# Longer lead of the picks, weights split by ScalarE and VectorE, low halves of the normalized features made by VectorE

**Profiler page.** One profiled execution on the slowest core, in us unless ns is written; L12 is line 12 of the kernel. 1 busy time (PEld: TensorE's weight loads), 2 busy tenths in 40 slices (PEclk: granted clock), 3 DMA queues, 4 the chain that ended last, 5 costly groups with the idle time before them and its releaser, 6 DMA issues.

```text
span 1193.1 us, 22042 instructions
## 1 busy us (share of the span) xinstructions
PE 1095.3 (92%) x8124; PEld 787.4 (66%) x8124; DVE 967.0 (81%) x1063; ACT 375.9 (32%) x439; POOL 404.9 (34%) x202
## 2 busy tenths in 40 slices
PE   5578898988989889989999999999999999999998
PEld 5576786877868665446656656656656656656677
DVE  8977787697876726999899899889889989989860
ACT  4401223122231222133233333333333333333364
POOL 3653022020120201044444344344334334334465
PEclk8698999999999999999999999999999999999999
DMA  8354444354443331200020020020020020010000
GB/s 291 88 94 107 124 114 117 107 124 125 109 121 89 91 104 36 88 27 27 18 80 26 18 79 26 18 79 26 18 79 26 18 79 26 18 62 26 1 36 18
DMA packets 115294, 82.34 MB, mean 69 GB/s; under 512 B 69616, under 2 KB 102512, under 8 KB 115248
## 3 DMA queue, kind: packets, MB, share of 16 engines
q1 hardware_dynamic: 77616, 51.00, 16.6%
q10 hardware_dynamic: 37104, 28.84, 7.5%
q0 software_dynamic: 528, 1.84, 0.5%
HBM read 52.30 MB, written 12.58 MB: 54 GB/s over the span
## 4 chain that ended last, share of the span: by engine, by line
PE 74%; DVE 11%; issue 9%; POOL 2%; DMA 2%; DVEq 1%; ACT 1%; ACTq 0%; POOLq 0%
PE ps L961 21%; PE ps L813 18%; PE ps L976 8%; PE ps L978 8%; PE ps L977 8%; PE ps L837 4%; PE ps L856 4%; DVE region L533 2%; PE ps L887 2%; PE ps L876 2%; DVE region L568 1%; DMA region<-in_adj 1%; DVE region L525 1%; DVE region L547 1%; POOL region L325 1%
## 5 line engine op out<-in xcount | busy, mean ns | idle before, releaser
L360 POOL TENSOR_TENSOR region<-region 128x1024 f16<-128x1024 f32 x128 | 292.1, 2285 | 433.2 <-ACT region L772 433.1
L976 PE MATMUL ps<-v_hi,region 128*128 (+1 forms) x1024 | 282.5, 276 | 17.2 <-DVE region L580 17.2
L813 PE MATMUL ps<-region 128*128 128x256 fp8e4 (+1 forms) x2304 | 247.1, 273 | 51.4 <-DMA region<-region 22.3
L978 PE MATMUL ps<-v_hi,region 128*128 (+1 forms) x1024 | 282.2, 276 | 0.0
L977 PE MATMUL ps<-v_lo,region 128*128 (+1 forms) x1024 | 281.5, 275 | 0.0
L961 PE MATMUL ps<-region,kT_hi 128*128 (+1 forms) x1024 | 265.6, 381 | 4.4 <-DVE region L533 4.4
L771 ACT ACTIVATE region<-region 128x1024 f16 (+1 forms) x128 | 135.2, 1056 | 425.8 <-DVE region L568 416.5
L813 PEld LDWEIGHTS ps<-region 128*128 128x128 f16 x2304 | 216.3, 103 | 80.2 <-issue 43.5
L547 DVE TENSOR_TENSOR region<-region 128x1024 f32<-128x1024 f32 x112 | 193.5, 1728 | 22.4 <-DVE region L533 20.0
L533 DVE SCALAR_TENSOR_TENSOR region<-region,ps 128x512 f32 (+2 forms) x256 | 165.3, 681 | 37.4 <-DVE region L525 23.7
L961 PEld LDWEIGHTS ps<-region,kT_hi 128*128 (+1 forms) x1024 | 99.9, 98 | 108.7 <-DVE region L533 6.2
(11 more groups left out here) (88 smaller groups left out, 807.5 us busy)
## 6 DMA issues: line engine op xcount, KB each, us to landing
region<-in_adj SPq DMA_DIRECT2D x32, 512.0 KB, 3.9
region<-in_adj ACTq DMA_DIRECT2D x64, 256.0 KB, 3.0
x_scratch<-region ACTq DMA_DIRECT2D x8, 512.0 KB, 2.6
q_scratch<-region ACTq DMA_DIRECT2D x8, 512.0 KB, 4.1
region<-q_scratch SPq DMA_DIRECT2D x8, 512.0 KB, 4.4
region<-x_scratch SPq DMA_DIRECT2D x8, 512.0 KB, 3.3
out<-region SPq DMA_DIRECT2D x8, 512.0 KB, 2.7
region<-in_x ACTq DMA_DIRECT2D x7, 512.0 KB, 3.3
```

Source lines behind the costliest of these rows:

```text
L360: nc.gpsimd.tensor_tensor(p_lo[:, slot], p_f[:, slot % 2], p_hi[:, slot], ALU.subtract).then_inc(p_ready, 1)
L813: nc.tensor.matmul(agg[par][:, d, cols], half[:, c * E + t, d * P:(d + 1) * P], picked8[:, par, 2 * c + t // 2, cols, t % 2], start=(c == ...
L976: nc.tensor.matmul(acc[:, e, 0:D + 1], hi, v_hi[:, tile, 0:D + 1], start=first, stop=False)
L978: last = nc.tensor.matmul(acc[:, e, 0:D + 1], lo, v_hi[:, tile, 0:D + 1], start=False, stop=final)
```

**Old kernel.**

| | before |
|---|---|
| time, median of 3 runs (lowest to highest) | 1195.37 us (1195.32 to 1196.79) |
| the profiled execution: time, span | 1194.97 us, 1193.1 us |
| mean granted TensorE clock, share of full | 0.969 |
| busy: TensorE matmuls, VectorE, GpSimd, ScalarE | 1095.3, 967.0, 404.9, 375.9 us |
| TensorE busy from 70 to 100 us | 17.74 of 30 us |
| TensorE busy from 240 to 440 us | 187.31 of 200 us |

**Task.**

```python
def gnn(x, fake_edge_mask, W1, b1, W2, b2):          # x: 4096 x 256
    _, idx = jax.lax.top_k(fake_edge_mask.astype(jnp.float32), 16)
    res = jnp.sum(x[idx], axis=1) / 16
    h = jax.nn.relu((x + res) @ W1 + b1)             # W1: 256 x 512
    return h @ W2 + b2

def attention(s, adjacency, Wq, Wk, Wv):             # 256 x 256 each
    q, k, v = s @ Wq.T, s @ Wk.T, s @ Wv.T
    mask = adjacency.T
    attn = jax.nn.softmax(jnp.where(mask, q @ k.T, -1e30), axis=1)
    return jnp.where(mask, attn, 0.0) @ v

h = jnp.maximum(_layernorm(x), 0.0)
x = x + gnn(h, adj, W1, b1, W2, b2)
h = jnp.maximum(_layernorm(x), 0.0)
x = x + attention(h, adj, Wq, Wk, Wv)
```

**Patch.**

- VectorE makes the eight low halves of the normalized features (`split_h`), in pairs between its pieces, and the low halves of the weights (`w_low`) in its block 1.
- ScalarE loads the five weight matrices through its queue after its first normalization and makes their high halves. Each has a staging place of its own. GpSimd keeps `post` and the low halves of the probabilities.
- The weight product moves from block 0 into block 1, behind `down(0)`, and its halves are made there.
- VectorE does 24 pieces in place of 23 ahead of `hid_low(0)`, and two more at the end of its block 1: from then on it has done 10 of the 16 pieces of block b, in place of 7, when it comes to `hid_low(b-1)`.

```diff
--- before.py
+++ after.py
@@ -32,7 +32,6 @@
 HID = 512
 PICK_BYTE = 2.0 ** -9
 PICK = 16
-LEAD = 5
 HID_SCALE = 1.0 / (PICK * PICK_BYTE)
 BLK = 512
 NB = N // BLK
@@ -157,7 +156,12 @@
             "p (b e d) -> p b e d", b=LN, e=E)[:, c % LN] for c in range(NB)]
         h_f = [v_lo[:].rearrange("p t d -> p (t d)").bitcast(F32).rearrange(
             "p (b e d) -> p b e d", b=LN, e=E)[:, c] for c in range(LN)]
-        w_f = [act_h[0].rearrange("p a b -> p (a b)").bitcast(F32), act_h[1].rearrange("p a b -> p (a b)").bitcast(F32)]
+        w_f = [act_h[0].rearrange("p a b -> p (a b)").bitcast(F32).rearrange("p (c n) -> p c n", c=DC),
+               act_h[1].rearrange("p a b -> p (a b)").bitcast(F32).rearrange("p (c n) -> p c n", c=HC),
+               q_out[:, 0].rearrange("p a b -> p (a b)").bitcast(F32).rearrange("p (c n) -> p c n", c=DC),
+               q_out[:, 1].rearrange("p a b -> p (a b)").bitcast(F32).rearrange("p (c n) -> p c n", c=DC),
+               h2[:, 0:DC, :]]
+        w_split = (w1, w2, wq, wk, wv)
 
 
         q_in = carve([2, 2, DC, BLK], F16, 2)
@@ -181,17 +185,18 @@
         ps = ctx.enter_context(nc.psum_tensor("ps", [P, 8, BLK], F32))
         agg = [ps[:, 0:2, :], ps[:, 2:4, :]]
         pa = ps[:, 4:8, :]
-        wqk_ps = pa[:, 0, :].rearrange("p (a n) -> p a n", a=DC)
+        wqk_ps = pa[:, 3, :].rearrange("p (a n) -> p a n", a=DC)
         sc = ps[:, 0:4, :]
         mc = ps[:, 3, :]
         acc = ps[:, 4:8, :]
 
         adj_loaded = [sem(f"adj_loaded{q}") for q in range(E)]
         x_loaded = [sem(f"x_loaded{i}") for i in range(NB)]
-        w_loaded = [sem(f"w_loaded{i}") for i in range(2)]
+        w_loaded = [sem(f"w_loaded{i}") for i in range(5)]
         b_loaded, xres_loaded, x1_stored, q_stored = sem("b_loaded"), sem("xres_loaded"), sem("x1_stored"), sem("q_stored")
         adj_in_loaded, q_loaded, x1_loaded, out_stored = sem("adj_in_loaded"), sem("q_loaded"), sem("x1_loaded"), sem("out_stored")
-        consts_ready, w_split, pool_order, dve_order = sem("consts_ready"), sem("w_split"), sem("pool_order"), sem("dve_order")
+        consts_ready, w_hi, w_lo = sem("consts_ready"), sem("w_hi"), sem("w_lo")
+        pool_order, dve_order = sem("pool_order"), sem("dve_order")
         dve_consts, place_ready = sem("dve_consts"), sem("place_ready")
         ln0_stats, ln0_std, ln0_scale, ln0_h, h_hi_ready, h_ready = (sem(s) for s in (
             "ln0_stats", "ln0_std", "ln0_scale", "ln0_h", "h_hi_ready", "h_ready"))
@@ -306,41 +311,6 @@
             nc.gpsimd.memset(v_hi[:, :, D:D + 1], 1.0).then_inc(consts_ready, 1)
 
 
-            loads = ((W1.rearrange("(c p) n -> p c n", p=P), w1), (W2.rearrange("(c p) n -> p c n", p=P), w2),
-                     (Wq.rearrange("(c p) n -> p c n", p=P), wq), (Wk.rearrange("(c p) n -> p c n", p=P), wk),
-                     (WvT.rearrange("(c p) n -> p c n", p=P), wv))
-
-            def staged(n):
-                c, width = loads[n][0].shape[1:]
-                return w_f[n % 2][:, 0:c * width].rearrange("p (c n) -> p c n", c=c)
-
-            def load_w(n):
-                pool.dma_start(staged(n), loads[n][0]).then_inc(w_loaded[n % 2], 16)
-
-            def split_w(n):
-                src, w = staged(n), loads[n][1]
-                pool.wait_ge(w_loaded[n % 2], 16 * (n // 2 + 1))
-                order.mark(nc.gpsimd.tensor_copy(w[0], src))
-                order.wait()
-                nc.gpsimd.tensor_tensor(w[1], src, w[0], ALU.subtract).then_inc(w_split, 1)
-
-            def split_h(c):
-                pool.wait_ge(h_hi_ready, c + 1)
-                nc.gpsimd.tensor_tensor(h_lo[:, c * E:(c + 1) * E, :], h_f[c % LN],
-                                        h_hi[:, c * E:(c + 1) * E, :], ALU.subtract).then_inc(h_ready, 1)
-
-
-            for c in range(NB):
-                split_h(c)
-                if c == 1:
-                    load_w(0)
-                    load_w(1)
-                for n in {5: (0,), 6: (1,), 7: (2, 3, 4)}.get(c, ()):
-                    split_w(n)
-                    if n + 2 < len(loads):
-                        pool.wait_ge(w_split, n + 1)
-                        load_w(n + 2)
-
             def post(b):
                 pool.wait_ge(xres_loaded, 16 * (b + 1))
                 nc.gpsimd.tensor_tensor(x1, x1, b2_four, ALU.add).then_inc(xres_ready, 1)
@@ -350,6 +320,7 @@
                                             ALU.subtract).then_inc(act_lo, 1)
 
             pool.wait_ge(b_loaded, 32)
+            pool.wait_ge(w_lo, 2)
             with pool.Fori(0, NB) as b:
                 post(b)
 
@@ -402,6 +373,12 @@
                 for m in range(first, min(last, NB * E * 4)):
                     piece(m // (4 * E), m // 4 % E, m % 4)
 
+            def split_h(c):
+                for i in (c, c + 1):
+                    dve.wait_ge(h_hi_ready, i + 1)
+                    nc.vector.tensor_tensor(h_lo[:, i * E:(i + 1) * E, :], h_f[i % LN],
+                                            h_hi[:, i * E:(i + 1) * E, :], ALU.subtract).then_inc(h_ready, 1)
+
             def stats(srcs, s, k):
 
                 for i, src in enumerate(srcs):
@@ -446,14 +423,21 @@
             ln0_a(2)
             pieces(4, 5)
             ln0_b(2)
-            pieces(5, 8)
+            pieces(5, 6)
+            split_h(0)
+            pieces(6, 8)
             ln0_a(4)
             pieces(8, 9)
             ln0_b(4)
+            split_h(2)
             ln0_a(6)
             pieces(9, 10)
             ln0_b(6)
-            pieces(10, 18)
+            pieces(10, 11)
+            split_h(4)
+            pieces(11, 14)
+            split_h(6)
+            pieces(14, 18)
 
             def hid_low(b):
                 dve.wait_ge(hid_hi, b + 1)
@@ -492,24 +476,39 @@
                 nc.vector.tensor_tensor(wqk[1], wqk_ps, wqk[0], ALU.subtract).then_inc(qk_w_lo, 1)
 
 
-            weights_low()
-            at_piece = 18 + LEAD
+            def w_low(n):
+                dve.wait_ge(w_hi, n + 1)
+                nc.vector.tensor_tensor(w_split[n][1], w_f[n], w_split[n][0], ALU.subtract).then_inc(w_lo, 1)
+
+            at_piece = 24
             pieces(18, at_piece)
             for b in range(1, NB):
                 hid_low(b - 1)
+                if b == 1:
+                    w_low(0)
+                    w_low(1)
                 pieces(at_piece, at_piece + 1)
                 if b >= 2:
                     q_low(b - 2)
                 pieces(at_piece + 1, at_piece + 2)
                 if b >= 2:
                     v_low(b - 2)
+                else:
+                    w_low(2)
+                    w_low(3)
+                    w_low(4)
                 pieces(at_piece + 2, at_piece + 11)
                 add_residual(b - 1)
                 pieces(at_piece + 11, at_piece + 12)
                 scale_h(b - 1)
+                if b == 1:
+                    weights_low()
                 pieces(at_piece + 12, at_piece + 16)
                 h_low(b - 1)
                 at_piece += 16
+                if b == 1:
+                    pieces(at_piece, at_piece + 2)
+                    at_piece += 2
             hid_low(NB - 1)
             q_low(NB - 2)
             v_low(NB - 2)
@@ -721,15 +720,32 @@
                 act.dma_start(adj_in[:, jb % NMASK].bitcast(U8),
                               adj_v[jb, :, :, bass.ts(i, BLK)]).then_inc(adj_in_loaded, 16)
 
-            for c in range(0, NB, 2):
+            def load_w(n, w):
+                act.dma_start(w_f[n], w.rearrange("(c p) n -> p c n", p=P)).then_inc(w_loaded[n], 16)
+
+            def w_high(n):
+                act.wait_ge(w_loaded[n], 16)
+                nc.scalar.copy(w_split[n][0], w_f[n]).then_inc(w_hi, 1)
+
+            def weights_high():
+                act.wait_ge(qk_w_done, 1)
+                nc.scalar.copy(wqk[0], wqk_ps).then_inc(qk_w_hi, 1)
+
+            ln0(0)
+            for n, w in enumerate((W1, W2, Wq, Wk, WvT)):
+                load_w(n, w)
+            for c in range(2, NB, 2):
                 ln0(c)
-            act.wait_ge(qk_w_done, 1)
-            nc.scalar.copy(wqk[0], wqk_ps).then_inc(qk_w_hi, 1)
+            for n in range(5):
+                w_high(n)
             act.wait_ge(b_loaded, 32)
             hid_high(0)
             for b in range(1, NB):
                 for c in range(HC):
                     relu(b - 1, c)
+                if b == 1:
+                    weights_high()
+                    act.wait_ge(w_lo, 5)
                 std_h(b - 1)
                 store_x1(b - 1)
                 relu_h(b - 1)
@@ -915,8 +931,6 @@
                               ((2,), (0, 1, 2, 3, 4, 5)), ((0,), (6, 7)), ((1,), (6, 7)), ((2,), (6, 7))):
                 for c in cs:
                     sum_picks(0, c, tiles[0], 1)
-            pe.wait_ge(w_split, 5)
-            weight_product()
             for c in range(NB):
                 sum_picks(0, c, 3, 1)
             add_self(0)
@@ -928,15 +942,23 @@
```

(10 more changed lines are left out.)

**Predicted.** Two limits were taken for the first 430 us: GpSimd's splitting until block 1, then TensorE with standstills. Gains of 13.5, 2.8, 19.1 and 5.0 us, less 1.7 and 1.5, sum to 37: 1159 us, range 1148 to 1174.

**After the run.** Change in run time: -3.3%.

The changed kernel takes 1157.33 us (median of 4 runs, 1157.15 to 1157.56); the kernel before took 1196.08 us beside it. The ratio is 0.9674, with a 95% interval of 0.9659 to 0.9688: 3.3% faster.

The account below looks back on a forecast made before the run.

Parts of the forecast that it names:

- the score stages shifted whole: Score stages, behind the blocks: claimed to shift whole with the gain ahead of them; no size of their own.
- Block 1 begins at 80 us, 13.5 earlier: Block 0 to block 1: the awaited pick done at 74 us, block 1 begun at 80, 13.5 us gained.
- Block 1's first sums at full clock, 2.8 gained: TensorE at the begin of block 1: first sums take 3.65 us instead of 6.41, 2.8 us gained.
- The moved product costs 1.7 in block 1: Weight product, moved from block 0 into block 1: gives 1.7 us back.
- Later picks of block 1 may cost 1.5: VectorE in block 1: later picks, behind the weights' low halves, may cost 1.5 us.
- The six standstills go, 19.1: TensorE in blocks 2 to 7: picks finished before the block turns, so pauses of 3.2 us each go, 19.1 us.
- The forecast's slow case: VectorE late in blocks 0 and 1, weight loads delay rows, standstills stay at another low half: 1203 us; slower 0.04.
- The slow restarts go, 5.0: TensorE's first sums after standstills: 5.32 us against 3.65, three times, go with the standstills, 5.0 us gained.
- the forecast's 37: Whole kernel: the sum of the forecast's gains and costs, 37 us, for a predicted 1159 us.

**Why the prediction was right.**

The main cause is twofold, and each half was shown by runs that undid it or did it alone. About 23 of the 38 us that the trace gained come from VectorE's order. In the kernel before, TensorE stood 3.2 us at the begin of each of blocks 2 to 7 (the standstills, 19.1 us), and in some blocks its first sums then ran slowly (the slow restarts): the pick tile that it wanted stood in VectorE's program behind the low half of the hidden values, which VectorE can make only when TensorE has ended the sums of the block before. Raising the lead by one piece in the kernel before took 23.1 us off, and taking the longer lead out of the changed kernel brought the 19.1 us of standstills back (1182.35 us). The other 15.4 us are an earlier begin of block 1, and their largest part is that GpSimd's weight splitting no longer holds up VectorE: with it given back to GpSimd alone, block 1 began 9.3 us later and the kernel took 1165.33 us.

The turn to block 2 shows the first half. Before, the low half of the hidden values (137.86), then the pick, then its transfer (from 140.45), then the sums, 3.18 us after TensorE was free (the profile names no releaser for this pause; that it ends with the transfer follows from the times, and from the two runs that changed the lead):

```profile
137.86 1.22 DVE L460 SCALAR_TENSOR_TENSOR region<-ps,region 128x1024 f16<-128x1024 f32 x1 [3.12 <-ACT region L657]
...
139.20 1.23 DVE L398 TENSOR_TENSOR region<-region 128x2048 uint16<-128x2048 uint16 x1
...
140.45 1.95 SPq L232 DMA_TRANSPOSE region<-region  x1
...
145.18 3.65 PE L813 MATMUL ps<-region 128*128 128x256 fp8e4 x32 [3.18 <-issue]
```

After, the same pick ends some 9 us ahead of that low half (line 444), and the sums follow without a wait:

```profile
116.36 1.22 DVE L369 TENSOR_TENSOR region<-region 128x2048 uint16<-128x2048 uint16 x1
...
126.49 1.19 DVE L444 SCALAR_TENSOR_TENSOR region<-ps,region 128x1024 f16<-128x1024 f32 x1
...
127.24 3.65 PE L829 MATMUL ps<-region 128*128 128x256 fp8e4 x32
```

| kernel | second pick tile of block 1 ready at (us) | block 1 begins (us) | from there to the first mask load (us) | time (us) |
|---|---|---|---|---|
| before | 89.14 | 93.57 | 337.5 | 1196.08 |
| changed | 73.74 | 78.18 | 315.0 | 1157.33 |
| before, one more piece of lead | 87.91 | 92.33 | 315.8 | 1172.74 |
| before, weight product moved | 86.35 | 90.79 | 340.4 | 1194.69 |
| changed, lead undone from block 2 on | 73.78 | 79.59 | 339.9 | 1182.35 |
| changed, feature halves on GpSimd | 74.65 | 79.06 | 313.5 | 1156.69 |
| changed, weights split on GpSimd | 82.60 | 87.51 | 315.5 | 1165.33 |

The tile in the first column is the one that TensorE waits for at the begin of block 1. The third column is the chain's start of the first mask load, with which the score stages begin (431.08 us before, 393.19 after), less the begin of block 1. It has two levels, 313 to 316 with the longer lead and 337 to 340 without. What follows it is the same 762 us before and after (1193.1 - 431.08, 1155.4 - 393.19): the score stages shifted whole, as forecast.

Point by point:

- *Block 1 begins at 80 us, 13.5 earlier, as VectorE loses 18 us of stretching beside GpSimd, 5.0 of idleness and a wait, and takes on 10 of subtractions.* It began at 78.18, 15.4 earlier; the pick tile that it waits for, forecast for 74, ended at 73.74. The working holds: from 18 us to that tile's end, the scans, the 128x16 operations and the small normalization steps fell by 18.9 us, the idleness ahead of the product's low half by 5.0 and that half itself by 0.7, and the low half of the hidden values with the wait ahead of it, 2.4, came behind the tile; the eight subtractions cost 9.4, and a term that was missing cost 2.6, in which VectorE stood while ScalarE issued the weight loads. That makes 15.0 of the 15.4. The forecast's begin was late because it left 6 us between the tile's end and the sums; it is 4.4 before and after. The idleness is a gain only together with the rest, though: with the product moved alone, VectorE didn't stand but ran its pieces beside GpSimd's last splits, up to 3.33 us for one of 1.22, and the begin of block 1 gained 2.8.
- *Block 1's first sums at full clock, 2.8 gained.* Wrong: they took 5.86 us against 6.41, a gain of 0.55. TensorE still stood 5.02 us ahead of them for the turned tile, and its granted clock was 0.50, the lower level (1.2 GHz), from 78 to 82 us, and 1.00 from 84 on; before, it was 0.50 from 93.5 to 97.
- *The moved product costs 1.7 in block 1.* It cost 1.33.
- *Later picks of block 1 may cost 1.5.* They cost nothing: no wait for a turned tile shows after 78.18 us.
- *The six standstills go, 19.1.* Five went whole; in block 2 a wait of 1.57 us for the low half of v came in their place. There a scan of VectorE took 4.27 us beside a GpSimd addition and put that half off. The forecast's slow case feared such a standstill, tied to another low half; it came, but in one block and half as long.
- *The slow restarts go, 5.0.* They did, and gave 5.8: three first sums of 5.32 us and two of 3.65 take 3.49 in blocks 3 to 7.

Worked out from the rows, 15.4 + 0.55 - 1.33 + (19.1 - 1.57) + 5.8 = 38.0 us, where the chain moved by 37.9. The mechanism was right in both halves; that the forecast's 37 comes so near is in part luck, since the 2.25 missing of the first sums and the 1.57 of the new wait were made good by the earlier begin, by the restarts and by the 1.5 not paid. Of the 15.4 us the runs give 9.3 to the weight splitting, 2.8 to the product's place and 1.2 to that pick tile's place ahead of the hidden values' low half; the low halves of the features are no gain (0.9 us with them on VectorE, and no difference in time). Some 2 us of the 15.4 stay unassigned, since the parts act on each other; and no run put the weight loads back into GpSimd's queue, so what their move gave isn't shown.

How GpSimd holds up VectorE is to be read from two lines of GpSimd's and VectorE's timelines of the changed kernel, in block 1 (line 316 adds a bias, 349 and 353 are the two scans of a pick):

```profile
78.45 4.03 POOL L316 TENSOR_TENSOR region<-region 128x1024 f32<-128x1024 f32 x1 [76.17 <-DVE region L481]
```

```profile
78.05 2.28 DVE L349 TENSOR_TENSOR_SCAN region<-region 128x1024 bf16<-128x1024 uint8 x1
80.37 4.26 DVE L353 TENSOR_TENSOR_SCAN region<-region 128x1024 bf16<-128x1024 uint8 x1
```

The GpSimd addition, 2.35 us when alone, begins beside a scan, and ends 2.15 us after that scan (80.33 to 82.48); the next scan, 2.35 when alone, begins beside the addition and ends 2.15 us after it (82.48 to 84.63). They take turns, whole operation by whole operation. The Trainium skill, "SBUF — State Buffer", section "Who interferes with whom", states this: a VectorE instruction with two SBUF inputs contends with a GpSimd instruction that reads SBUF, the port pair that they share is an exclusive lock, and the order of issue decides which of them is blocked, whereas a VectorE instruction with a single SBUF input outside the two-port modes does not contend. The traces agree: the scans and the 128x16 maxima wait, the eight normalization statistics, with one input, take 2.70 us with GpSimd busy or idle, and the 16-bit scaling by a constant, with one input as well, went from 0.69 to 2.50 us behind a GpSimd subtraction when the weights were put back; the section counts such scalings among the operations that can use both ports.

**What to carry to other kernels.**

When an engine that runs in program order stands at the same place in every block, look which of its items the waiting engine wants there, and move that one item ahead of the one that depends on the waiting engine itself: one piece of lead was worth 23 us here. Count a good part of the work on GpSimd as work on VectorE as long as VectorE's operations read two tensors from SBUF: ten weight operations that nobody waited for, 15.6 us on GpSimd, cost VectorE 8.9 us. Taking away a wait of VectorE beside such work gained little (2.8 us for a wait of 5.0), because its operations moved into the contention.

**What the runs showed of the hardware that was not expected.**

- A pause of the same 3.2 us was followed by first sums of 5.32 us in some blocks and 3.65 in others: three of six in the kernel before (blocks 3, 5 and 6), four of six with the longer lead undone and with the product moved alone. The granted clock was 0.60 from 293 to 297 us in the kernel before, behind a pause with slow sums, and 1.00 from 244 to 248, behind one without. What decides it was not settled.
- Five loads issued in a row held ScalarE's queue for 2.6 us, and so VectorE, which waited for ScalarE's next result.
- A subtraction of 128x1024 elements took 2.1 us on GpSimd alone and 1.21 on VectorE alone, yet having the eight of them on either engine made no difference to the time (1156.69 us on GpSimd, 1157.33 on VectorE): on GpSimd they held up VectorE by about as much as they spared it.
